# Feed-forward: the first level of a Hadamard transform on GpSimd, and all lower parts of the middle blocks on GpSimd

### What is the reference?

```python
def hbitlinear(x, w, bits):
    xh = fwht(x)              # Hadamard transform of the last axis, over sqrt(n)
    xq = act_quant(xh, bits)  # round(x * 127 / absmax of the token), and back
    wq = weight_quant(w)      # -1, 0, 1 times the mean of abs(w)
    return jnp.einsum('bsh,oh->bso', xq, wq)
...
h = hbitlinear(hidden_states, w_up, ACT_BITS)      # 512 -> 1024
h = jnp.square(jax.nn.relu(h))
out = hbitlinear(h, w_down, ACT_BITS)              # 1024 -> 512
```

### What was edited?

GpSimd forms the sum and the difference of the two halves of each normalized tile (`folded`), TensorE transposes these, and the first transform is two products with a 256x256 Hadamard matrix instead of one with a 512x512 matrix. The part of the lower halves (`u_lo`) that VectorE made is made by GpSimd, in two operations. The scalar `unit` is no longer computed for every tile: its weight factor is squared once, ahead of the loop, and `back` is computed behind `factor2`.

```diff
...
             def S(n):
-                pool.wait_ge(u_hi, 2 * n + 2)
-                alone(pool, lone["pool"])
-                pool.tensor_tensor(u[1][:, 2:4], v[:, 2:4], u[0][:, 2:4].bitcast(F32),
-                                   ALU.subtract).then_inc(u_ready[1], 1)
-
-            over_windows(pool, nothing, nothing, nothing, nothing, U, V, S, nothing, nothing, nothing,
+                for half in range(2):
+                    at = slice(2 * half, 2 * half + 2)
+                    pool.wait_ge(u_hi, 2 * n + half + 1)
+                    alone(pool, lone["pool"])
+                    pool.tensor_tensor(u[1][:, at], v[:, at], u[0][:, at].bitcast(F32),
+                                       ALU.subtract).then_inc(u_ready, 1)
+
+            def T(s):
+                pool.wait_ge(xn_ready, s + 1)
+                if not is_at(s, 0):
+                    pool.wait_ge(t_done, s)
+                low, high = xn[:, 0:D // 2], xn[:, D // 2:]
+                pool.tensor_tensor(folded[:, 0:D // 2], low, high, ALU.add)
+                pool.tensor_tensor(folded[:, D // 2:], low, high, ALU.subtract).then_inc(xn_folded, 1)
+
+            over_windows(pool, T, nothing, nothing, nothing, U, V, S, nothing, nothing, nothing,
                          nothing, nothing)
...
-            def S(n):
-                dve.wait_ge(u_hi, 2 * n + 1)
-                dve.tensor_tensor(u[1][:, 0:2], v[:, 0:2], u[0][:, 0:2].bitcast(F32),
-                                  ALU.subtract).then_inc(u_ready[0], 1)
-
             def R1(s, i):
 
-                dve.tensor_scalar(unit[:, :], bound[:, bass.ds(s, 1)], F["scale_w"][:, 0:1], 1.0 / QMAX,
-                                  ALU.mult, ALU.mult).then_inc(small, 1)
-                dve.wait_ge(small, 6 * s + 1)
-                dve.tensor_scalar(gain[:, :], unit[:, :], unit[:, 0:1], H_MID, ALU.mult, ALU.mult).then_inc(small, 1)
+                dve.tensor_scalar(gain[:, :], bound[:, bass.ds(s, 1)], bound[:, bass.ds(s, 1)],
+                                  square_unit[:, 0:1], ALU.mult, ALU.mult).then_inc(small, 1)
                 for j in range(2):
                     dve.wait_ge(w_done, 2 * s + j + 1)
                     ins = dve.tensor_reduce(amax2[:, j:j + 1], w_ps[j][:, :], AX.X, ALU.max,
                                             apply_absolute_value=True)
                 ins.then_inc(small, 1)
-                dve.wait_ge(small, 6 * s + 3)
+                dve.wait_ge(small, 5 * s + 2)
                 dve.tensor_scalar(top[:, :], amax2[:, 0:1], amax2[:, 1:2], gain[:, 0:1], ALU.max,
                                   ALU.mult).then_inc(small, 1)
-                dve.wait_ge(small, 6 * s + 4)
+                dve.wait_ge(small, 5 * s + 3)
                 dve.tensor_scalar(bound2[:, :], top[:, :], 1e-5, None, ALU.max).then_inc(small, 1)
-                dve.wait_ge(small, 6 * s + 5)
+                dve.wait_ge(small, 5 * s + 4)
                 dve.reciprocal(rec2[:, :], bound2[:, :]).then_inc(small, 1)
-                dve.tensor_scalar(back[:, i % 2:i % 2 + 1], bound2[:, :], F["scale_w"][:, 1:2], 1.0 / QMAX,
-                                  ALU.mult, ALU.mult)
-                dve.wait_ge(small, 6 * s + 6)
+                dve.wait_ge(small, 5 * s + 5)
                 dve.tensor_scalar(factor2[:, :], rec2[:, :], gain[:, 0:1], QMAX, ALU.mult,
                                   ALU.mult).then_inc(factor2_done, 1)
+                dve.tensor_scalar(back[:, i % 2:i % 2 + 1], bound2[:, :], F["scale_w"][:, 1:2], 1.0 / QMAX,
+                                  ALU.mult, ALU.mult).then_inc(back_done, 1)
 
...
+                dve.wait_ge(back_done, s + 1)
...
-            over_windows(dve, T, H1, H2, nothing, nothing, V, S, nothing, R1, R2, nothing, D2)
+            dve.tensor_scalar(square_unit[:, :], F["scale_w"][:, 0:1], F["scale_w"][:, 0:1], H_MID / QMAX ** 2,
+                              ALU.mult, ALU.mult).then_inc(unit_ready, 1)
+            dve.wait_ge(unit_ready, 1)
+            over_windows(dve, T, H1, H2, nothing, nothing, V, nothing, nothing, R1, R2, nothing, D2)
 
         @block.tensor
         def _(pe):
             pe.wait_ge(id_ready, 1)
 
             def T(s):
-                pe.wait_ge(xn_ready, s + 1)
+                pe.wait_ge(xn_folded, s + 1)
                 if not is_at(s, 0):
                     pe.wait_ge(t_split, s)
                 for k in range(KD):
-                    mm = pe.transpose(t_ps[:, k * P:(k + 1) * P], xn[:, k * P:(k + 1) * P], ident[:, :])
+                    mm = pe.transpose(t_ps[:, k * P:(k + 1) * P], folded[:, k * P:(k + 1) * P], ident[:, :])
                 mm.then_inc(t_done, 1)
 
             def H1(s, i):
                 pe.wait_ge(t_split, s + 1)
                 if not is_at(s, 0):
                     pe.wait_ge(xq_copied, s)
-                for k in range(KD):
-                    for part in range(2):
-                        mm = pe.matmul(h_ps[:, :], xt[part][:, k * P:(k + 1) * P], h3[:, k, 0:D],
-                                       start=(k == 0 and part == 0), stop=(k == KD - 1 and part == 1))
+                for half in range(2):
+                    for k in range(2):
+                        at = (2 * half + k) * P
+                        for part in range(2):
+                            mm = pe.matmul(h_ps[:, half * 256:(half + 1) * 256], xt[part][:, at:at + P],
+                                           h3[:, k, 0:256], start=(k == 0 and part == 0),
+                                           stop=(k == 1 and part == 1))
                 mm.then_inc(h_done, 1)
 
             def Q(s, i):
@@ -2027,8 +2041,7 @@
                     mm.then_inc(up_done, 1)
 
             def W(s, i, n):
-                for half in range(2):
-                    pe.wait_ge(u_ready[half], n + 1)
+                pe.wait_ge(u_ready, 2 * n + 2)
                 if not is_at(s, 0):
                     pe.wait_ge(y2_done, s)
                 for m in range(M):
```

More of the change, by code:

```diff
@@ L1674, in feed_forward @@
         xn = sb("xn", [P, D])
+        folded = sb("folded", [P, D])
         xt = [sb("xt_" + n, [P, D], F32R) for n in ("hi", "lo")]
@@ L1688, in feed_forward @@
         amax2 = sb("amax2", [P, 2])
-        unit = sb("unit", [P, 1])
         gain = sb("gain", [P, 1])
@@ L1706, in feed_forward @@
         id_ready = sem("id_ready")
-        xn_ready, t_done, t_hi, t_split = sem("xn_ready"), sem("t_done"), sem("t_hi"), sem("t_split")
+        xn_ready, xn_folded, t_done, t_copied = sem("xn_ready"), sem("xn_folded"), sem("t_done"), sem("t_copied")
+        t_split = sem("t_split")
+        square_unit = sb("square_unit", [P, 1])
+        unit_ready = sem("unit_ready")
         h_done, amax_done, bound_done = sem("h_done"), sem("amax_done"), sem("bound_done")
@@ L1713, in feed_forward @@
         v_done = [sem(f"v_done{i}") for i in range(2)]
-        u_ready = [sem(f"u_ready{i}") for i in range(2)]
+        u_ready = sem("u_ready")
         u_hi, w_done = sem("u_hi"), sem("w_done")
         small = sem("small")
+        back_done = sem("back_done")
         factor2_done, y2_done, clip2_done = sem("factor2_done"), sem("y2_done"), sem("clip2_done")
@@ L1850, in T @@
                 act.wait_ge(t_done, s + 1)
-                act.activation(xt[0][:, :], t_ps[:, :], ACT.Copy).then_inc(t_hi, 1)
+                act.activation(xt[0][:, :], t_ps[:, :], ACT.Copy).then_inc(t_copied, 1)
                 if not is_at(s, TILES - 1):
@@ L1905, in T @@
             def T(s):
-                dve.wait_ge(t_hi, s + 1)
+                dve.wait_ge(t_copied, s + 1)
                 dve.tensor_tensor(xt[1][:, :], t_ps[:, :], xt[0][:, :].bitcast(F32),
```

### What did one profiled run look like?

One profiled execution on the slowest core, in us unless ns is written; L12 is line 12 of the kernel. 1 busy time (PEld: TensorE's weight loads), 2 busy tenths in 40 slices (PEclk: granted clock), 3 DMA queues, 4 the chain that ended last, 5 costly groups with the idle time before them and its releaser, 6 DMA issues. The chain is left out here.

```text
span 1991.5 us, 31843 instructions
## 1 busy us (share of the span) xinstructions
PE 1798.0 (90%) x10689; PEld 1536.8 (77%) x10702; DVE 1174.0 (59%) x3040; ACT 976.6 (49%) x2322; POOL 511.3 (26%) x451
## 2 busy tenths in 40 slices
PE   4999999999999999699965799999999999927875
PEld 3899999988999999588854687888788878715664
DVE  7444444444444444665546577777777777655886
ACT  3454545554545544533324454545454545456764
POOL 0232323232323222000000333333333333203432
PEclk9999999999999999899987899999999999968998
DMA  4201011010101010354312101011010010020001
GB/s 161 85 23 53 27 57 53 21 53 21 53 21 53 32 64 22 102 180 154 122 51 84 26 26 40 11 40 34 16 34 21 29 40 11 12 105 1 27 21 38
DMA packets 39410, 100.62 MB, mean 51 GB/s; under 512 B 4928, under 2 KB 6592, under 8 KB 37568
## 3 DMA queue, kind: packets, MB, share of 16 engines
q1 hardware_dynamic: 39360, 99.98, 14.7%
HBM read 66.40 MB, written 25.17 MB: 46 GB/s over the span
## 5 line engine op out<-in xcount | busy, mean ns | idle before, releaser
L1277 POOL TENSOR_TENSOR head_raw<-head_raw,x_rr 128x512 f32<-128x512 f32 x128 | 133.3, 1041 | 276.0 <-DVE x_rr L1361 276.0
L535 DVE CUSTOM_DVE_ANT_0 a_prob<-a_s,a_mask 128x128 f32<-128x128 f32 x256 | 59.0, 286 | 198.6 <-PE a_s L607 196.7
L1311 ACT ACTIVATE head_raw<-head_raw,x_nb 128x256 f32<-128x256 f32 x256 | 128.5, 503 | 85.7 <-DVE x_nb L1381 78.9
L48 PE MATMUL a_bank<-a_wv_hi,xT_hi 128*128 128x256 f32 x512 | 145.8, 285 | 0.0
L50 PE MATMUL a_bank<-a_wv_hi,xT_lo 128*128 128x256 f32 x512 | 143.4, 280 | 0.0
L49 PE MATMUL a_bank<-a_wv_lo,xT_hi 128*128 128x256 f32 x512 | 142.7, 279 | 0.0
L514 DVE SCALAR_TENSOR_TENSOR a_sk<-a_e,a_sk 128x256 f32<-128x256 f32 x64 | 28.3, 442 | 178.2 <-ACT a_sk L439 178.2
L458 ACT ACTIVATE a_prob<-a_prob,a_nb 128x128 f32<-128x128 f32 x256 | 99.3, 389 | 59.0 <-DVE a_nb L540 59.0
L367 POOL TENSOR_TENSOR a_prob<-a_prob,a_rr 128x512 f32<-128x512 f32 x64 | 66.7, 1042 | 234.7 <-DVE a_rr L547 234.7
L438 ACT ACTIVATE a_e<-a_bank 128x256 f32<-128x256 f32 x128 | 49.1, 384 | 157.4 <-PE a_bank L50 157.4
L1376 DVE CUSTOM_DVE_ANT_0 head_raw<-x_s,t_mask 128x256 f32<-128x256 f32 x256 | 98.5, 422 | 38.9 <-PE x_s L50 25.6
(11 more groups left out here) (303 smaller groups left out, 5606.1 us busy)
## 6 DMA issues: line engine op xcount, KB each, us to landing
attT<-a_att SPq DMA_DIRECT2D x32, 512.0 KB, 2.6
head_raw<-attT SPq DMA_DIRECT2D x16, 1024.0 KB, 6.3
head_raw<-in_xw SPq DMA_DIRECT2D x8, 1024.0 KB, 4.9
x_qr<-x_qr_low SPq DMA_DIRECT2D x128, 64.0 KB, 2.0
X<-in_x SPq DMA_DIRECT2D x4, 1024.0 KB, 8.7
raw_q<-in_wq SPq DMA_DIRECT2D x8, 512.0 KB, 3.9
raw_k<-in_wk SPq DMA_DIRECT2D x8, 512.0 KB, 4.7
raw_v<-in_wv SPq DMA_DIRECT2D x8, 512.0 KB, 5.4
```

Source lines behind the costliest of these rows:

```text
L48: pe.matmul(out, lh, rh, start=first, stop=False)
L535: ins = dve.tensor_tensor_reduce(prob[:, h, t, :], s_ps[h][:, t * P:(t + 1) * P], mask[:, :], 1.0, -3e38, ALU.add, ALU.max, mx[:, h, t:t + 1])
L1277: pool.tensor_tensor(prob[:, t], prob[:, t], rr[:, t, :].unsqueeze(2).to_broadcast([P, 2, KEYS]), ALU.mult).then_inc(p_ready, 1)
L1311: ins = act.activation(prob[:, t, h, :], prob[:, t, h, :], ACT.Exp, bias=nb[:, t, h:h + 1], scale=X_SCALE, accum_out=rs[:, t, h:h + 1])
```

### How long did it take before?

| | before |
|---|---|
| time, median of 3 runs | 1994.74 us (1994.36 to 1996.74) |
| the profiled execution's own time | 1993.27 us |
| its span | 1991.5 us |
| mean granted TensorE clock | 0.965 of full speed |
| TensorE busy | 1798.0 us (90%) |
| VectorE busy | 1174.0 us (59%) |
| ScalarE busy | 976.6 us (49%) |
| GpSimd busy | 511.3 us (26%) |
| in 1880 to 1900 us, of 20: TensorE, VectorE, ScalarE, GpSimd busy | 16.49, 17.90, 14.85, 8.55 |

### What was expected?

The feed-forward stage was taken as bound by a loop of in-order queues, not one full engine; 3.3 us in each of 7 windows, 23 us, plus 2 us for second folds and the end, gave 2019 us, range 2007 to 2029.

### Did it help?

| | before | after |
|---|---|---|
| time, median | 1995.24 us (1994.36 to 1996.74, 4 runs) | 2036.92 us (2036.02 to 2040.83, 4 runs) |
| the profiled execution's own time | 1993.27 us | 2037.67 us |
| its span | 1991.5 us | 2035.7 us |
| mean granted TensorE clock | 0.965 | 0.946 |

A forecast was written before the change was run, and what follows sets the result against it.

The forecast's parts named there:

- the direction: Whole kernel: slower by over 0.2% at a chance of 0.87, within 0.2% at 0.05, faster at 0.08.
- The delay itself: Feed-forward windows: transposes wait for GpSimd's fold behind the sums of the squares, so ScalarE's copy starts about 4.1 us late.
- so the shift is passed on whole: Work in order behind ScalarE's copy moves along with its delay: 4.1 - 0.8 = 3.3 us in each of 7 windows.
- The saving: VectorE's chain: no `unit` step, 0.22 us twice a window, and `back` behind the factor, some 0.8 us a window.
- The end of the stage: Second fold of a window behind GpSimd's trailing subtraction, and the end with one engine making all lower parts: 2 us.
- What was called worth almost nothing: VectorE's lower parts, 3.10 us a window, little on the path; TensorE's first transform with half its columns, almost nothing.

### Why the direction was right and the size too small

**The main cause.** The transposes wait for a fold that stands in the wrong place of GpSimd's queue. The fold of a tile is queued behind the two sums of the squares, though its input, the normalized tile, lies ready 10.0 us before (1900.72 us, the fold at 1910.72 us). With only the fold moved ahead of GpSimd's lower parts and sums, every operation kept, the kernel took 1996.65 us, 1.0005 times the kernel before, instead of 1.0209 times: the place of 1.4 us of work makes the 2%. (Ratios are to the kernel before as measured beside each run, 1995 to 1999 us.)

**The delay itself: right, and half a us short.** A window runs here from one scaling of the second product on ScalarE to the next of the same kind, two tiles later. The prediction said that ScalarE's copy of the transposed tile would start 4.1 us late in each window, and that everything in order behind it would shift along. In a run that held TensorE's clock up (below) it is 4.6 us late (8.88 us after the scaling, instead of 4.24 us). The half us is the fold, 0.71 + 0.72 us where 1.1 us was taken from half of a wider operation of another kind, and sums of 3.0 instead of 2.8 us.

**The step that failed: "so the shift is passed on whole", with 4.1 - 0.8 = 3.3 us a window.** More than the shift was passed on: a middle window grew by 6.6 us, from 20.77 to 27.38 us. The missing term is TensorE's clock. In its wait of 6.83 us for the fold its granted clock fell from 1.00 to 0.50, from 2.4 to 1.2 GHz (the mean from 1900 to 1920 us is 0.83; in the kernel before it was 1.00 from 1840 to 1940 us), and the work behind the wait, which is the critical work of the window, ran at half speed: the transposes in 1.11 instead of 0.61 us, the second half of the up product in 3.62 instead of 1.91 us. ScalarE's second relu waited 0.96 us for that product and VectorE 2.75 us for the down product behind it. With 24 throwaway products on TensorE in the wait, in five of the seven windows, the same up products took 1.91 us, the window 25.06 us, and the kernel 2025.26 us, ratio 1.0141; so the clock costs 2.3 us a window. With 16 such products the up products were short in two of the five windows only, and the kernel took 2034.03 us, ratio 1.0185. The Trainium skill, "TensorE: Matmul & The Clock Gate", section "HAM oscillation — how this bites in real kernels", describes this in a kernel whose bursts of products are separated by waits, there for transfers, and each begin cold; this trace agrees, with 1.11 against 0.61 us.

**The saving: too large.** The shorter scalar steps of VectorE were put at 0.8 us a window; the rest of the window, at full clock, is only 0.37 us shorter (16.18 instead of 16.55 us from the copy to the next scaling). That is what the step for `unit` gave: from the first of these steps to the scaling behind them it takes 2.44 instead of 2.63 us, twice a window. Moving `back` gave nothing, since the factor starts 0.20 us after the reciprocal with `back` between them and without. So 4.64 - 0.37 = 4.27 us of delay and 2.3 us of clock stand against the 3.3 us forecast, and the 41.5 us gathered by the last of the seven windows against 23 us.

**The end of the stage: a near number without its reason.** The 2 us estimated for the second fold of a window and for the end, where one engine makes all lower parts, met 2.7 us from the last copy to the end of the span. But ScalarE's copy behind the second fold starts 2.25 us after its scaling, against 2.13 us before. And the end took 67.7 us in the change, 69.3 us with the lower parts split over both engines again, and 64.8 us with the fold early and all lower parts on GpSimd, against 65.0 us before. So the runs do not bear that reason out, and what costs 2.7 us there stays open.

**What was called worth almost nothing.** For the lower part taken from VectorE that was right: with the lower parts split over both engines again, and the fold left in place, the kernel took 2037.35 us, ratio 1.0202. Once the fold is out of the way they are a small loss: without the fold, with products of 512 columns, but with all lower parts on GpSimd, the kernel took 2002.4 us, ratio 1.0027, a window of 21.95 us. For the half-wide products it was nearly right within the windows (1.0 us over six of them) but not for the stage's start-up. With them and the fold early the kernel took 1996.65 us, 5.8 us less than without both, and the start-up, from the first normalization to the first scaling of the second product, 51.69 instead of 54.62 us. TensorE's granted clock was 0.50 to 0.58 there, and ScalarE waited 1.7 us less for a tile's factor. In the change the late fold outweighed this gain.

### What carries over to other kernels?

When a step moves to another engine, look up what stands ahead of it in that engine's in-order queue at that point, not only how long it takes and whether the engine has time: GpSimd was idle for half of the window (13.8 us busy of 27.4 us), and the 1.4 us of work still began 10.0 us after its input was ready; put a step right behind its input's arrival. When TensorE is made to wait, price the work behind the wait at both levels of its clock, when that work is on the path; here 2.3 us of half clock came on top of 4.3 us of delay.

### What did the runs show of the hardware beyond that?

VectorE's rounding from float32 to bf16 took 0.69 us for 1024 columns alone, and 2.65 us in the changed kernel's window when GpSimd's subtraction of two tensors was under way; the second step, in bf16, 0.43 us alone, and 1.37 us when one of GpSimd's sums was under way. It was a wait more than a slower rate: the first ended 0.55 us after that subtraction (1908.24 and 1907.69 us), the second 0.29 us after that sum (1909.64 and 1909.35 us), and in the windows at 1932 and 1960 us it was the same within 0.01 us. Where VectorE came first it could be the other way round: in the kernel before, a second step began 0.02 us ahead of GpSimd's sum and took 0.43 us, and the sum 1.54 us instead of 1.27 us. VectorE's maximum over PSUM, beside GpSimd's sums, stayed at 0.68 us. The Trainium skill, "GPSIMD Engine Reference", section "8. Key points", says that GpSimd shares its SBUF interfaces with VectorE and that VectorE instructions of some kinds contend with it there; these rows agree. So work moved from VectorE to GpSimd came back as slower work on VectorE: 3.10 us of lower part left it, and 2.9 us of rounding time came in (2.65 + 1.37 instead of 0.69 + 0.43).

Useless products made a kernel faster: the 24 of them, 5.7 us of TensorE time in each of five windows, saved 2.3 us of such a window.
